# A vision tower's token group in two halves, half a step apart

## The edit

Each group's tiles are taken as two halves of two tiles. A slot, half a step long, handles three halves: `old` gets LN[2], its bands and its store, `now` both softmax attentions and the router, `new` its tokens, LN[0] and first products. The rest of the order is a fixed interleaving on each engine. Every half owns four PSUM banks and half of the arena, and the image norm has statistics of its own. The router's products and the second layer's value products are one product of 328 columns instead of two of 136 and 192. GpSimd divides the softmax weights of all tiles, where VectorE divided those of two tiles of four. Operations that covered four tiles (routing, anchors, states) now cover two.

```diff
+class Half:
+
+
+
+    def __init__(self, step, shift, snap=None, known=None):
+        self.step, self.shift, self.snap, self.known = step, shift, snap, known
+        self.p = shift % 2
+        self.tiles = (2 * self.p, 2 * self.p + 1)
+        self.pair = slice(2 * self.p, 2 * self.p + 2)
+        self.exists = snap is not None or 0 <= 2 * step + shift < HALVES
+        self.has_former = snap is not None or 2 * step + shift >= 2
+        self.has_latter = snap is not None or 2 * step + shift + 2 < HALVES
+
+    def at(self, each, more=0):
+
+        return self._value(2 * each, each * self.shift + more)
+
+    def row(self, each, more=0):
+        return self.step * (2 * each) + (each * self.shift + more)
+
+    def of_step(self, each, more=0):
+        return self._value(each, each * (self.shift // 2) + more)
+
+    def _value(self, by_step, more):
+        if self.snap is None:
+            return self.step * by_step + more
+        if (by_step, more) not in self.known:
+            self.known[by_step, more] = self.snap(self.step * by_step + more)
+        return self.known[by_step, more]
+
+
...
+        by_half = arena[:, :].rearrange("p (s n) -> p s n", s=2)
+
+        def of_tile(start, size):
+            return [by_half[:, t // 2, start + t % 2 * size:start + (t % 2 + 1) * size] for t in range(GROUP)]
+
+        above, ties = ([ln[:, :, :].rearrange("p t n -> p (t n)")[:, p * 2 * D + n * 128:p * 2 * D + (n + 1) * 128]
+                        .rearrange("p (t n m) -> p t n m", t=2, n=8) for p in range(2)] for n in range(2))
+        qk_t = [x.rearrange("p (c n) -> p c n", c=6) for x in of_tile(0, 768)]
+        prob = of_tile(1536, 768)
+        prob_t = [x.rearrange("p (c n) -> p c n", c=6) for x in of_tile(3072, 768)]
+        fe, fr = of_tile(1536, 2 * D), of_tile(1536 + 4 * D, 2 * D)
+        parts = [by_half[:, p, 1536:1536 + 6 * D].rearrange("p (k t n) -> p k t n", k=3, t=2) for p in range(2)]
+        loc_t = [x.rearrange("p (g j n) -> p g j n", g=NHG, j=HG) for x in of_tile(3072, 768)]
+
+
+        bands = [by_half[:, p, 0:512].rearrange("p (t n) -> p t n", t=2) for p in range(2)]
+        mean_ln = of_tile(4224, D)
...
+        def own_bank(t, at, cols):
+            return at_bank(t // 2 * 4 + at, cols)
+
+        def tok_bank(t):
+            return own_bank(t, 2 + t % 2, D)
+
         def norm_bank(s, t):
-
-            return at_bank({0: (4, 5, 2, 3), 1: (0, 4, 2, 6), 2: (0, 2, 4, 6)}[LN.index(s)][t], 3 * TILE)
-
-        def lora_bank(t, k, n):
-
-            return at_bank(((0, 1), (4, 3), (2, 5), (6, 7))[t][k], n)
+            return own_bank(t, t % 2 * (3 if s is LN[0] else 2), 3 * TILE)
+
+        def first_qk_bank(t):
+            return own_bank(t, (0, 3)[t % 2], 2 * D)
+
+        def first_v_bank(t):
+            return own_bank(t, (2, 1)[t % 2], D)
+
+        def qk_bank(t):
+            return own_bank(t, t % 2 * 2, 2 * D)
+
+        def v_bank(t, cols=D):
+            return own_bank(t, t % 2 * 2 + 1, cols)
 
         def route_bank(t):
-            return at_bank((5, 7)[t % 2], GATE)
-
-
+            return v_bank(t, D + GATE)[:, D:]
+
+
+        def turned_down_bank(p):
+            return at_bank(4 * (1 - p) + 1, 2 * TILE)
+
+        def heads_banks(t):
+            return own_bank(t, t % 2 * 2, 2 * BANK)
 
         def weights_bank(t, cols):
-            return at_bank((4, 6, 0, 2)[t], cols)
+            return own_bank(t, t % 2 * 2, cols)
 
         def projected_bank(t):
-            return at_bank((5, 7, 1, 3)[t], D)
-
-
-
-        def band_qkv(t, k, cols):
-            return at_bank(2 * t + k, cols)
-
-        def kv_bank(t, b):
-            return at_bank(4 * (t // 2) + b, 2 * NHG * 2 * VAUG)
-
-        def heads_bank(t):
-            return at_bank((2, 0, 6, 4)[t], 2 * BANK)
+            return own_bank(t, t % 2 * 2 + 1, D)
 
         def score_banks(p):
 
             return ps[p][:, :].rearrange("q (j c) -> q j c", j=HG)[:, :, 0:2 * NHG * SEQ]
 
-        anchor_bank = at_bank(0, NHG * 2 * GROUP * VAUG)[0:AROWS, :]
-        global_bank = at_bank(1, NHG * 2 * GROUP * VAUG)
-        lin_banks = ps[1][:, :].rearrange("q (j c) -> q j c", j=HG)[:, :, 0:GROUP * NHG * LIN] \
-            .rearrange("q j (u v) -> q u j v", v=LIN)
+
+        def kv_bank(p, b):
+            return at_bank(4 * p + b, 2 * NHG * 2 * VAUG)
+
+        def features_banks(t):
+            return own_bank(t, 2 - t % 2 * 2, 2 * BANK)
+
+        def anchor_bank(p):
+            return at_bank(4 * p, NHG * 4 * VAUG)[0:AROWS, :]
+
+        def global_bank(p):
+            return at_bank(4 * p + 1, NHG * 4 * VAUG)
+
+        def lin_banks(p):
+            return ps[p][:, :].rearrange("q (j c) -> q j c", j=HG)[:, :, 256:256 + 2 * NHG * LIN] \
+                .rearrange("q j (u v) -> q u j v", v=LIN)
 
 
 
         def local_bank(t):
-            return at_bank(2 + t % 2, 2 * HEADS * VAUG)[:, t // 2 * HEADS * VAUG:(t // 2 + 1) * HEADS * VAUG]
+            return own_bank(t, 2 + t % 2, HEADS * VAUG)
 
         def local_banks(p):
-            return ps[0][:, 2 * BANK:].rearrange("q (t c) -> q t c", t=2)[:, :, p * HEADS * VAUG:(p + 1) * HEADS * VAUG]
+            return ps[p][:, 2 * BANK:].rearrange("q (t c) -> q t c", t=2)[:, :, 0:HEADS * VAUG]
 
...
+            def route(half, u):
+
+                if not half.exists:
+                    return
+                t = half.tiles[u]
+                pe.wait_ge(LN[1].copied, half.at(2, u + 1))
+                products(v_bank(t, D + GATE), tok(t), qkv_w[1], slice(2 * D, 3 * D + GATE)).then_inc(RT.mm, 1)
+
+            def base_qk(half, u):
+                if not half.exists:
+                    return
+                t = half.tiles[u]
+                pe.wait_ge(LN[1].copied, half.at(2, u + 1))
+                products(qk_bank(t), tok(t), qkv_w[1], slice(0, 2 * D))
+
...
+            def slot(step, number, snap=None, known=None):
+                old, now, new = (Half(step, number + n, snap, known) for n in (-1, 0, 1))
+                scores(AT[0], now)
+                turn_normed(LN[2], old, 0)
+                turn_normed(LN[2], old, 1)
+                band_products(old, 0)
+                band_products(old, 1)
+                keys_values(old)
+                turn_weights(AT[0], now, 0)
+                turn_second_features(old)
+                turn_weights(AT[0], now, 1)
+                weigh_values(AT[0], now, 0)
+                scores_by_head(old)
+                weigh_values(AT[0], now, 1)
+                project(0, now, 0)
+                project(0, now, 1)
+                anchors(old)
+                local(old)
+                global_states(old)
+                anchored_strided(old)
+                turn_normed(LN[1], now, 0)
+                turn_normed(LN[1], now, 1)
+                route(now, 0)
+                base_qk(now, 0)
+                route(now, 1)
+                tokens(new, 0)
+                tokens(new, 1)
+                turn_down(now)
+                base_qk(now, 1)
+                add_experts(now, 0)
+                add_experts(now, 1)
+                turn_bands(old)
+                turn_heads(AT[1], now, 0)
+                turn_heads(AT[1], now, 1)
+                project_bands(old)
+                scores(AT[1], now)
+                turn_normed(LN[0], new, 0)
+                turn_normed(LN[0], new, 1)
+                first_products(new, 0)
+                first_products(new, 1)
+                turn_heads(AT[0], new, 0)
+                turn_weights(AT[1], now, 0)
+                turn_heads(AT[0], new, 1)
+                turn_weights(AT[1], now, 1)
+                weigh_values(AT[1], now, 0)
+                weigh_values(AT[1], now, 1)
+                project(1, now, 0)
+                project(1, now, 1)
+                image_means(old)
...
+            def slot(step, number, snap=None, known=None):
+                old, now, new = (Half(step, number + n, snap, known) for n in (-1, 0, 1))
+                split_high(LN[2], old, 0)
+                split_high(LN[2], old, 1)
+                copy_normed(LN[2], old, 0)
+                copy_normed(LN[2], old, 1)
+                exponentials(AT[0], now, 0)
+                take_features(old, 0)
+                take_features(old, 1)
+                exponentials(AT[0], now, 1)
+                copy_features(old, 0)
+                copy_weights(AT[0], now, 0)
+                copy_features(old, 1)
+                copy_weights(AT[0], now, 1)
+                copy_output(0, now, 0)
+                copy_output(0, now, 1)
+                split_high(LN[1], now, 0)
+                split_high(LN[1], now, 1)
+                copy_normed(LN[1], now, 0)
+                copy_normed(LN[1], now, 1)
+                take_gates(now, 0)
+                take_gates(now, 1)
+                exp_gates(now)
+                copy_down(now)
+                copy_bands(old)
+                copy_heads(AT[1], now, 0)
+                split_high(LN[0], new, 0)
```

(217 more changed lines are left out.)

1230 lines of the change are left out of this document (534 added, 696 removed).

## The computation

```python
tokens = patches(x) @ tok_W.T + tok_b                        # 64 images x 64 tokens x 192
h = tokens + attn0(layernorm(tokens))                        # 12 heads, rotary, causal softmax, w_o
z = layernorm(h)
qkv = z @ W_qkv.T + b + top2_of_8_lora_experts(z)            # router: softmax(z @ W_gate.T), rank 16
h = h + softmax_attention(qkv) @ W_proj.T + b_proj           # within one image
z = layernorm(h)
q, k, v = z @ qkv_w.T;  fmap = elu + 1
h = h + (w0*local_band(q,k,v) + w1*stride_band(q,k,v) + w2*anchor_band(q,k,v)) @ out_w.T
e = top1_of_3(mean_over_image(layernorm(h)) @ Wg)            # one expert for an image
out = h + p_e * (gelu(layernorm(h) @ W1[e] + b1[e]) @ W2[e] + b2[e])
```

## Baseline

| What | Value |
|---|---|
| measured time | 1244.33 us |
| profiled execution: time, span | 1243.78 us, 1242.1 us |
| PE busy | 990.9 us, 80% |
| PE weight loads busy | 876.8 us, 71% |
| DVE (VectorE) busy | 719.5 us, 58% |
| ACT (ScalarE) busy | 467.6 us, 38% |
| POOL (GpSimd) busy | 169.0 us, 14% |
| granted TensorE clock, mean | 0.868 |
| chain that ended last | PE 57%, DVE 19%, issue 8%, ACT 8%, POOL 4% |

### One profiled run, no edit

The page is one execution under the profiler, slowest core; times in us unless marked ns, Lnnn a source line. Parts: engine busy times, 40 slices in busy tenths (PEclk is TensorE's granted clock), DMA queues, the critical chain, the costliest instruction groups (busy, mean ns, idle before and its releaser), DMA issues.

```text
span 1242.1 us, 38127 instructions
## 1 busy us (share of the span) xinstructions
PE 990.9 (80%) x15437; PEld 876.8 (71%) x15438; DVE 719.5 (58%) x2155; ACT 467.6 (38%) x1041; POOL 169.0 (14%) x238
## 2 busy tenths in 40 slices
PE   3697878788877887788778877887788785499997
PEld 3576767677767776776667666776686674499996
DVE  4556456645763567357735773677366644466663
ACT  3435044514351344234423442344334340255553
POOL 1102010200110011001100110011001010033332
PEclk8798788878987888789888888888887895699999
DMA  9100020002000200020002000200010000011111
GB/s 367 37 14 2 3 78 1 15 3 78 1 14 4 78 1 14 4 77 2 14 4 77 2 14 3 70 9 14 3 57 17 15 3 14 26 39 43 43 39 24
DMA packets 34222, 41.06 MB, mean 33 GB/s; under 512 B 21088, under 2 KB 30720, under 8 KB 32672
## 3 DMA queue, kind: packets, MB, share of 16 engines
q1 hardware_dynamic: 31968, 35.62, 9.7%
q0 software_dynamic: 2112, 3.25, 1.1%
HBM read 26.12 MB, written 6.44 MB: 26 GB/s over the span
## 4 chain that ended last, share of the span: by engine, by line
PE 57%; DVE 19%; issue 8%; ACT 8%; POOL 4%; DMA 1%; SPq 1%; DVEq 0%; POOLq 0%; ACTq 0%
PE ps L422 6%; PE ps L549 5%; PE ps L823 5%; PE ps L795 5%; PE ps L469 5%; PE ps L429 3%; PE ps L689 3%; PE ps L460 3%; PE ps L480 2%; POOL rstd L1046 2%; PE ps L680 2%; POOL arena L1053 2%; ACT arena L874 2%; PE ps L509 2%; PE ps L649 2%
## 5 line engine op out<-in xcount | busy, mean ns | idle before, releaser
L422 PE MATMUL ps<-qkv_w,ln_t 128*128 128x384 f32 (+1 forms) x960 | 154.7, 315 | 17.7 <-ACT ln_t L854 16.6
L422 PEld LDWEIGHTS ps<-qkv_w,ln_t 128*128 128x128 f32 x960 | 143.8, 194 | 26.8 <-ACT ln_t L854 25.5
L1046 POOL TENSOR_TENSOR rstd<-var_eps,cst 128x2 f32<-128x2 f32 x64 | 44.3, 691 | 554.0 <-DVE var_eps L1127 554.0
L1174 DVE TENSOR_REDUCE row_max<-ps 128x12 f32<-128x768 f32 x64 | 59.7, 932 | 92.9 <-PE ps L460 92.2
L469 PE MATMUL ps<-cst,arena 128*128 128x128 f32 x384 | 72.9, 342 | 41.4 <-POOL arena L1053 41.4
L1053 POOL TENSOR_TENSOR arena<-arena,row_inv 128x768 f32<-128x768 f32 x32 | 47.1, 1473 | 332.6 <-DVE row_inv L1185 332.6
L973 ACT ACTIVATE o_t<-ps 128x64 f32<-128x64 f32 (+1 forms) x64 | 14.0, 244 | 204.4 <-PE ps L699 204.4
L874 ACT ACTIVATE arena<-ps 128x768 f32<-128x768 f32 x64 | 49.9, 809 | 108.7 <-PE ps L429 107.3
L469 PEld LDWEIGHTS ps<-cst,arena 128*128 128x128 f32 x384 | 56.0, 175 | 48.3 <-issue 46.9
L549 PE MATMUL ps<-tok_w,x_t 128*128 128x192 f32 x384 | 81.1, 382 | 9.2 <-DMA tok_b<-in_tok_b 9.2
L549 PEld LDWEIGHTS ps<-tok_w,x_t 128*128 128x128 f32 x384 | 78.8, 231 | 9.3 <-DMA tok_b<-in_tok_b 8.9
(11 more groups left out here) (216 smaller groups left out, 1982.8 us busy)
## 6 DMA issues: line engine op xcount, KB each, us to landing
x_t<-in_x SPq DMA_DIRECT2D x8, 1536.0 KB, 7.8
vals<-ln SPq DMA_DIRECT2D x64, 96.0 KB
arena<-resid SPq DMA_DIRECT2D x66, 48.0 KB, 2.0
out_h<-arena POOLq DMA_DIRECT2D x66, 48.0 KB, 1.8
resid<-h SPq DMA_DIRECT2D x32, 96.0 KB, 1.7
arena<-in_w SPq DMA_DIRECT2D x1, 2304.0 KB, 13.9
arena<-in_qkv_w SPq DMA_DIRECT2D x3, 576.0 KB, 9.0
w<-in_w SPq DMA_DIRECT2D x1, 1728.0 KB, 10.6
```

The costliest lines, as they stand in the source:

```text
L422: mm = pe.matmul(dst, ln_t[:, x_c, act_cols], w[:, w_c, w_cols], start=(n == 0), stop=stop and n == len(TERMS) - 1)
L1046: pool.tensor_tensor(rstd[:, p:p + 2], var_eps[:, p:p + 2], half_neg.to_broadcast([128, 2]), ALU.pow).then_inc(s.rstd, 2)
```

## On the chip

The changed kernel takes 1140.64 us (median of four runs, 1139.34 to 1142.97); the kernel before took 1244.26 us beside it.

The account below looks back on a forecast made before the run. The prediction took TensorE's work, 51 us per slot, as floor and the middle half's chain as limit on the gain. From 1244 us it took 107 us for the slots, added 35 for filling and draining: 1172 us, between 1105 and 1228.

Parts of the forecast that it names:

- TensorE sets the pace and idles in short gaps: Loop before the change: TensorE idle 19%, 24 us per step of 127.4 us; a second independent chain can fill most gaps.
- A slot of 57 us: Steady loop after the change: each slot takes 57 us instead of 63.7, so 16 x 6.7 = 107 us gained.
- the latencies of the middle half: Both attentions and routing of the middle half stand in one slot, about 50 us of latencies, limiting the gain.
- a floor of 51 us: TensorE work per half at the old clock: 51.8 us less 0.8 us for the joined product.
- 48 us named as a possibility: TensorE's work per half in the loop, perhaps 48 us instead of 51 if a better clock is granted.
- Filling and draining cost 35 us: Loop ends: the first half runs without bands beside it, the last half's bands alone, giving back about 35 us.
- Joining the router's and the value products: Second layer: one product of 328 columns cuts five products of each tile from 0.277 to 0.195 us, 0.8 us per half.
- Giving all divisions to GpSimd: Softmax weights: GpSimd gets all four divisions instead of two and is the slower engine for them; no size given.
- The way to a slower kernel: Fixed orders of four engines lock both chains, slots take 63 us or more, no gap filled: about 1262 us; slower 0.11.

## Looking back

### Why the prediction was right, and where its terms were off

The main cause of the measured 103.6 us is that two independent chains now run side by side, the banded part of one half in the gaps of the softmax attentions of the next. A half is two tiles, and a slot, half a step long, works on three halves at a time. With the same instructions, banks and arena, but each half's bands done ahead of the attentions, the kernel took 1606.41 us: a slot of 85.3 us instead of 54.6, TensorE idle 33% of it instead of 12%. In the changed kernel a step's worth of work takes 109.2 us instead of 127.4. 10.8 of these 18.2 us are idle time of TensorE (24.2 to 13.4 us), and 7.3 are busy time. By estimate 4 to 5 of the 7.3 come from the granted clock, 0.91 instead of 0.87, and 1.6 from joining two narrow products into one. The Trainium skill, "Perfetto Trace Analysis", Optimization Strategy, says that a kernel whose most-contended engine changes over time may gain by interleaving those regimes. Here the trace agrees: from 436 to 440 us of the kernel before VectorE was busy 3.8 of 4 us and TensorE 1.4, from 462 to 468 us TensorE 6.0 of 6 us and VectorE 2.7, and interleaved TensorE is idle 12% of the time instead of 19%.

Point by point:

- TensorE sets the pace and idles in short gaps, which a second chain can fill: right. It predicted 24 us idle per step, and the trace has 24.2 before and 13.4 after.
- A slot of 57 us instead of half a step's 63.7, held up by the latencies of the middle half: the mechanism stood, the size was off. It came out at 54.6 us. Over 16 halves this is 16 x 9.1 = 145.6 us gained, not 107. The estimate kept 6 us of idle time per slot above a floor of 51 us of work; the idle time measured is 6.7 us, but the work itself is 47.9 us, not 51. The middle half's own chain, guessed at about 50 us, took 48.9 us where no bands stood beside it, between the first row maxima of the first two slots (46.5 and 95.4 us).
- The work of TensorE shrank more than was put into the sum. The floor of 51 us was taken at the old clock (127.4 x 0.81 / 2 is 51.6 us, not the 51.8 of the prediction, less 0.8 for the join), with 48 us named as a possibility at a better clock. At the new clock of 0.91 it got those 48 us. By estimate 2 to 2.5 us per half are the clock; the rest was not traced.
- Filling and draining cost 35 us: too little. The part of the kernel with attentions took 996.9 us before, 22.3 us less than eight full steps of 127.4, and takes 903.6 us now, 30.0 us more than 16 full slots of 54.6. Together that is 52.3 us given back. The 35 us were meant for the new ends alone; that the kernel before is itself shorter than eight full steps was left out. The drain, the last half's bands with nothing beside them, lasts from 911.5 to 948.0 us, 36.5 us.
- Start and end were left out of the sum. The first attention starts 4.0 us earlier, since it waits for two tiles instead of four, and what follows the last projection is 5.2 us shorter. 145.6 - 52.3 + 4.0 + 5.2 = 102.5 us, which is what the spans differ by.
- The time came within 31 us of the forecast partly by luck. The slots gained 38.6 us more than was forecast and the ends gave back 17.3 us more, so two errors went against each other.
- Joining the router's and the value products into one of 328 columns saves 0.8 us per half: right at the full clock, wrong for the place. The two narrow products took 0.277 us in the kernel before, at the full clock. The joined one takes 0.267 us where it stands, at half the clock for the most part, so against the kernel before only 0.1 us per half is saved. In the run with useless products that kept the clock up it took 0.198 us, close to the estimated 0.195. Taken apart again in its place, the kernel took 1169.68 us, 29.0 us more, since the extra products then run at the low clock too.
- Giving all divisions to GpSimd, the slower engine, is a cost: wrong. With the second tile of each half divided on VectorE again the kernel took 1155.3 us, 14.7 us more. A division is 1.475 us on GpSimd and 0.96 on VectorE, but that tile's division on VectorE stands ahead of its copy of the band states, which TensorE waits for, and on GpSimd it stood beside it. A part of the 14.7 us is that VectorE then also waits for GpSimd's division of the first tile, 15.5 us in all. The Trainium skill, "GPSIMD Engine Reference", Engine selection, sends elementwise work with two inputs to VectorE because GpSimd is about twice as slow. The trace agrees on the direction, with a factor of 1.5, and the run shows that in this order of work the slower engine was still the better place.
- The way to a slower kernel, two chains locked together by fixed orders at 63 us or more per slot, did not come about. The chain that ended last still alternates between both halves, but in a steady slot no wait of TensorE is longer than 1.8 us. The 1262 us given for that case do not come out of the prediction's own terms either: with 63 us per slot they are 1244 - 16 x 0.7 + 35 = 1268 us.

The clock is a cause of its own, and not yet used up. From 220 us on it falls to 0.50 for 10 us of every slot with all three halves. In the slot read here that is from 493.7 to 500.5 us, behind products of 17 and 68 columns with two gaps of 0.47 and 0.62 us, and from 527.8 to 531.2 us, behind products of 2 columns and a gap of 1.2 us. Seventeen useless bf16 products of 320 columns per slot, put into those two stretches, raised the clock to 0.98 and brought the kernel from 1140.64 to 1117.66 us. The same seventeen in a stretch that is dense already made it 1165.51 us. Of the 6.7 us per two slots between those two runs, 4.2 us are busy time of TensorE for as many products, at a clock of 0.98 against 0.92, and 2.5 us are idle time that the products filled. Which of the two stretches matters more stays open, and so does whether the thin products or the gaps among them bring the fall: the added products changed both.

### What to carry to other kernels

If an engine idles in many short gaps while others finish a link, give it a second chain that is independent, even at the price of smaller pieces: two tiles at a time were far worse than four when run alone (85.3 us against 63.7) and better when two chains were interleaved (54.6). Price the filling and draining from the rows of both ends, and look at the granted clock in each stretch of the new order, because a product costs by the clock of the place where it stands. A division on a slower engine that is idle can beat one on a faster engine that sits in the chain, if the other engines need not wait for it.

### What was not expected of the hardware

- TensorE's clock fell at gaps of well under a microsecond and stayed low while the engine was busy. In the 8 us from 494 to 502 it was busy 96%, at a granted clock of 0.50 for the first six. Ahead of that it had done 96 products of 17 columns and twelve of 68, with idle gaps of 0.47 and 0.62 us, and the clock fell at the start of the second. Adding wide products there closed the gaps and kept the clock up. The Trainium skill, "TensorE: Matmul & The Clock Gate", What's actually happening, has it that "the default state is throttled, and activity releases the throttle". The rows agree: the clock fell where the engine had paused and came back, at 500.5 us, after it had been busy since 494.3 us.
- More work made the kernel faster: 17 products per slot added, 23.0 us saved.
- 15 products of 328 and 384 columns took 4.08 us at mostly half clock and 2.65 us at the full one, without any change to them.
- A division on GpSimd (1.475 us) instead of VectorE (0.96 us) made the kernel faster, where its second tile's division stood ahead of a link that TensorE waits for.
